# Two units of row spectra ahead of the scan, six inside it in half pieces, and the image loads on other queues

## The diff under test

Two units instead of four are made ahead of the scan (`EARLY`). The other six are made inside it, in 96 half pieces of two channels, one in every third row from row 4 on, behind the second third of the row's convolution and not behind the first. One instruction of ScalarE copies a half piece from both banks. ScalarE makes all copies of row spectra, VectorE none. The sixteen image loads move from ScalarE's queue, eight to SyncE's, behind the spectrum loads, and eight to GpSimd's. VectorE does the image sums in one go, with no spectrum copies between them, and TensorE has no unit left behind the sums' matmuls.

```diff
     VCH = 8
     VR = 128
     UNITS = 2 * (H // VR)
-    EARLY = 4
+    EARLY = 2
     VSLOTS = 4
 
-    PIECE_ROW, PIECE_STEP = 8, 11
+    PIECE_ROW, PIECE_STEP = 4, 3
     T_AHEAD, Y_AHEAD = 3, 5
 
     N2 = float(2 * H * W)
...
@@ -229,6 +230,14 @@
                 eng.wait_ge(s, value)
 
 
+        def load_modes(eng, h):
+            for ri in range(2):
+                for i in range(BG):
+                    rows = 64 * h + 32 * ri
+                    src = O_dram[2 * (BG * h + i) + ri].rearrange("kx ky d -> ky kx d")
+                    eng.dma_start(O[rows:rows + 32, i].rearrange("p (kx d) -> p kx d", d=C), src).then_inc(o_in[h], 16)
+
+
         def tile_loaded(n):
             return 16 * HH * (n // 3 + 1)
 
...
@@ -251,11 +260,11 @@
 
         def v_act(n, k):
             if n < EARLY:
-                return 12 * n + [2, 3, 5, 6, 8, 9, 11, 12][k]
-            return 12 * EARLY + 16 * (n - EARLY) + 2 * k + 2
-
-        def v_dve(n, k):
-            return 4 * min(n, EARLY - 1) + ((k + 1) // 2 if n < EARLY else 4)
+                return 16 * n + 2 * k + 2
+            return 16 * n + k + 1
+
+        def v_last(n):
+            return 16 * n + 16
 
 
         FILLS = [0, 1, 2, 3] + [f % 3 for f in range(2 * EARLY - 4)] + [f % 2 for f in range(2 * (UNITS - EARLY))]
...
@@ -268,8 +277,8 @@
 
         def piece_at(t):
             p, rest = divmod(t - PIECE_ROW, PIECE_STEP)
-            if rest == 0 and 0 <= p < 8 * (UNITS - EARLY):
-                return EARLY + p // 8, p % 8
+            if rest == 0 and 0 <= p < 16 * (UNITS - EARLY):
+                return EARLY + p // 16, p % 16
             return None
 
         block = ctx.enter_context(nc.Block())
...
@@ -316,8 +325,7 @@
             def store_row_spectra(n):
                 hb, pp = divmod(n, 2)
                 for x in range(2):
-                    sp.wait_ge(v_copied_act, v_act(n, 7))
-                    sp.wait_ge(v_copied_dve, v_dve(n, 7))
+                    sp.wait_ge(v_copied, v_last(n))
                     dst = V_dram[VR // VCH * hb:VR // VCH * (hb + 1), :, 2 * pp + x].rearrange("n p m -> p n m")
                     sp.dma_start(dst, VS[v_slot(n, x)].rearrange("p (n h) d -> p n (h d)", h=VCH)
                                  ).then_inc(v_stored[v_slot(n, x)], 16)
...
             load_chunk(0)
             load_chunk(1)
             for n in range(2):
...
@@ -362,7 +371,7 @@
                 if t % VCH == 0 and t // VCH + 2 < H // VCH:
                     load_spectra(t // VCH + 2)
                 piece = piece_at(t - 1)
-                if piece is not None and piece[1] == 7:
+                if piece is not None and piece[1] == 15:
                     store_row_spectra(piece[0])
             store_row(H - 1)
             for slot in range(4):
...
@@ -392,6 +401,9 @@
             for b in range(B - 1):
                 turn_modes(pool, b, x_stored, b + 1, xc_in)
 
+            pool.wait_ge(o_stored, 128)
+            load_modes(pool, 0)
+
 
         @block.tensor
         def _(pe):
...
@@ -488,15 +500,15 @@
 
             idft_h = table("idft_h")
 
-            def row_idft(n, k, banks):
+            def row_idft(n, ch, count, banks):
                 hb, pp = divmod(n, 2)
-                for d in range(4):
+                for d in range(count):
                     for x in range(2):
                         for s in range(2):
                             to = 64 * (s ^ x)
                             rows = slice(64 * s, 64 * s + 64)
                             ins = nc.tensor.matmul(ps[banks[x]][to:to + 64, VR * d:VR * (d + 1)],
-                                                   LV[rows, 2 * pp + x, :, 4 * k + d],
+                                                   LV[rows, 2 * pp + x, :, ch + d],
                                                    idft_h[rows, VR * hb:VR * (hb + 1)], start=True, stop=True)
                 ins.then_inc(v_done, 1)
 
...
@@ -505,12 +517,10 @@
                 for k in range(8):
                     turn = 8 * n + k
                     if turn >= 3:
-                        m = divmod(turn - 3, 8)
-                        pe.wait_ge(v_copied_act, v_act(*m))
-                        wait(pe, v_copied_dve, v_dve(*m))
-                    row_idft(n, k, (2 * (turn % 3), 2 * (turn % 3) + 1))
-
-            for n in range(EARLY - 1):
+                        pe.wait_ge(v_copied, v_act(*divmod(turn - 3, 8)))
+                    row_idft(n, 4 * k, 4, (2 * (turn % 3), 2 * (turn % 3) + 1))
+
+            for n in range(EARLY - 1 if EARLY > 2 else EARLY):
                 early_unit(n)
 
             pe.wait_ge(sums_ready, 2)
@@ -523,7 +533,8 @@
                 nc.tensor.matmul(ps[6][:, at], table("power0")[rows], R3[rows, 0:C * BG], start=False, stop=True)
                 ins = nc.tensor.matmul(ps[7][:, at], table("dc")[rows], O[rows, :, 0:C], start=True, stop=True)
                 ins.then_inc(half_summed if h == 0 else sums_done, 1)
-            early_unit(EARLY - 1)
+            if EARLY > 2:
+                early_unit(EARLY - 1)
 
 
             idft_w = table("idft_w")
...
@@ -586,9 +597,10 @@
                                                     start=(m == 0), stop=(m == 2))
                         if m == 2:
                             last.then_inc(conv_done, 1)
-                    if m == 0 and piece_at(t) is not None:
+                    if m == 1 and piece_at(t) is not None:
+                        n, k = piece_at(t)
                         wait(pe, out_done, 2 * (t - 1))
-                        row_idft(*piece_at(t), (6, 7))
+                        row_idft(n, 2 * k, 2, (6, 7))
 
 
             def transpose_r(t, g):
...
@@ -596,7 +608,7 @@
                 if g == 0:
                     wait(pe, out_done, 2 * t)
                     if piece_at(t + 1) is not None:
-                        pe.wait_ge(v_copied_act, v_act(*piece_at(t + 1)))
+                        pe.wait_ge(v_copied, v_act(*piece_at(t + 1)))
                 else:
                     pe.wait_ge(rt_first, t + 1)
                 pe.sem_inc(rt_begun, 1)
@@ -612,8 +624,7 @@
                                                        ident[rows, rows])
                 last.then_inc(rt_first if g == 0 else rt_done, 1)
 
-            pe.wait_ge(v_copied_act, v_act(EARLY - 1, 7))
-            pe.wait_ge(v_copied_dve, v_dve(EARLY - 1, 7))
+            pe.wait_ge(v_copied, v_last(EARLY - 1))
             for n in range(Y_AHEAD):
                 column_idft(n)
                 if n >= Y_AHEAD - T_AHEAD:
...
@@ -661,26 +672,23 @@
                 act.wait_ge(mix_done, e + 1)
                 nc.scalar.activation(O_part[:, BANK * e:BANK * (e + 1)], ps[e % 4][:, :], ACT.Copy).then_inc(o_copied, 1)
 
-            act.wait_ge(o_stored, 128)
-            for h in range(2):
-                for ri in range(2):
-                    for i in range(BG):
-                        rows = 64 * h + 32 * ri
-                        src = O_dram[2 * (BG * h + i) + ri].rearrange("kx ky d -> ky kx d")
-                        act.dma_start(O[rows:rows + 32, i].rearrange("p (kx d) -> p kx d", d=C), src).then_inc(o_in, 16)
-
-            def copy_piece(n, k, x, bank):
-                if k == 0:
-                    wait(act, v_stored[v_slot(n, x)], v_saved(n, x) - 16)
-                act.wait_ge(v_done, 8 * n + k + 1)
-                nc.scalar.activation(VS[v_slot(n, x)][:, :, 4 * k:4 * k + 4],
-                                     ps[bank][:, :].rearrange("p (d h) -> p h d", d=4), ACT.Copy).then_inc(v_copied_act, 1)
-
             for n in range(EARLY):
                 for k in range(8):
+                    act.wait_ge(v_done, 8 * n + k + 1)
                     for x in range(2):
-                        if not (x == 1 and k % 2 == 1):
-                            copy_piece(n, k, x, 2 * ((8 * n + k) % 3) + x)
+                        if k == 0:
+                            wait(act, v_stored[v_slot(n, x)], v_saved(n, x) - 16)
+                        nc.scalar.activation(VS[v_slot(n, x)][:, :, 4 * k:4 * k + 4],
+                                             ps[2 * ((8 * n + k) % 3) + x][:, :].rearrange("p (d h) -> p h d", d=4),
+                                             ACT.Copy).then_inc(v_copied, 1)
+
+            def copy_half_piece(n, k):
+                if k == 0:
+                    for x in range(2):
+                        wait(act, v_stored[v_slot(n, x)], v_saved(n, x) - 16)
+                act.wait_ge(v_done, 8 * EARLY + 16 * (n - EARLY) + k + 1)
+                bank = psum[:, 6 * BANK:8 * BANK].rearrange("p (x d h) -> p x d h", x=2, d=4)[:, :, 0:2]
+                nc.scalar.activation(VS_pair[:, :, 2 * k:2 * k + 2], bank, ACT.Copy).then_inc(v_copied, 1)
 
             act.wait_ge(var_ready, 2)
...
@@ -721,8 +729,7 @@
 
             for t in range(H):
                 if piece_at(t) is not None:
-                    for x in range(2):
-                        copy_piece(*piece_at(t), x, 6 + x)
```

(44 more changed lines are left out.)

## The computation

```python
def gn(v, G=16, eps=1e-5):                    # statistics over rows, columns and the 2 channels of a group
    g = v.reshape(B, H, W, G, C // G)
    m = mean(g, (1, 2, 4)); s = var(g, (1, 2, 4))
    return ((g - m) / sqrt(s + eps)).reshape(v.shape)

# layer 0
xf = rfft2(gn(x), axes=(1, 2))
out_low = einsum("bxyc,xycd->bxyd", xf[:, :32, :32, :], W)
x = x + irfft2(pad(out_low), s=(512, 512), axes=(1, 2))

# layer 1, a scan over the rows
def step(carry, row):
    r = relu(conv_row(row + carry) + b)       # 5 taps along the row, 32 channels to 32
    return r, r
_, rows = scan(step, zeros, rows_of(gn(x)))
out = x + rows
```

## Where the time went without the edit

| | us |
|---|---|
| median of three runs (lowest to highest) | 3443.91 (3438.91 to 3451.39) |
| the profiled execution's own time | 3439.27 |
| its span | 3437.5 |
| TensorE busy in the span | 3225.1 (94%) |
| VectorE busy | 2497.2 (73%) |
| ScalarE busy | 2000.6 (58%) |
| first matmul of the first row spectrum starts at | 807.74 |
| first convolution of the scan starts at | 909.67 |

### Its profile

One profiled execution on the slowest core, in us unless ns is written; L12 is line 12 of the kernel. 1 busy time (PEld: TensorE's weight loads), 2 busy tenths in 40 slices (PEclk: granted clock), 3 DMA queues, 4 the chain that ended last, 5 costly groups with the idle time before them and its releaser, 6 DMA issues.

```text
span 3437.5 us, 104674 instructions
## 1 busy us (share of the span) xinstructions
PE 3225.1 (94%) x43798; PEld 1675.1 (49%) x43798; DVE 2497.2 (73%) x4717; ACT 2000.6 (58%) x3972; POOL 48.7 (1%) x92
## 2 busy tenths in 40 slices
PE   6999999953799999999999999999999999999998
PEld 2333333333455555555555555555555555555555
DVE  4666566612678877888887878778888788888887
ACT  5666666612366665666665666656666566666665
POOL 1000000000000000000000000000000000000000
PEclk9999999966799999999999999999999999999999
DMA  9999999838778878888888888898888988888886
GB/s 404 419 405 406 409 409 407 341 58 176 233 219 231 228 219 252 249 230 233 226 253 242 230 228 233 237 253 229 235 227 236 266 230 237 237 234 225 238 241 180
DMA packets 1209310, 897.42 MB, mean 261 GB/s; under 512 B 81936, under 2 KB 1165328, under 8 KB 1175952
## 3 DMA queue, kind: packets, MB, share of 16 engines
q1 hardware_dynamic: 1186832, 884.35, 83.9%
q10 hardware_dynamic: 18896, 2.62, 0.6%
q0 software_dynamic: 3120, 3.76, 0.4%
HBM read 584.43 MB, written 306.18 MB: 259 GB/s over the span
## 4 chain that ended last, share of the span: by engine, by line
PE 86%; DMA 8%; DVE 2%; issue 2%; ACTq 1%; SPq 1%; ACT 0%; DVEq 0%
PE ps L585 38%; PE ps L544 15%; PE ps L611 9%; PE ps L411 9%; DMA arena<-in_x_dram 7%; PE ps L564 7%; PE ps L434 2%; PE ps L498 2%; ACTq L670 1%; PE ps L422 1%; PE ps L484 1%; SPq L287 1%; DVE arena L854 0%; DMA modes_out<-arena 0%; DVE arena L850 0%
## 5 line engine op out<-in xcount | busy, mean ns | idle before, releaser
L585 PE MATMUL ps<-arena,conv_w 64*64 64x512 f32 x12288 | 1439.7, 591 | 9.3 <-issue 9.3
L694 ACT ACTIVATE arena<-ps,bias 128x512 f32<-128x512 f32 x1024 | 703.0, 688 | 935.2 <-PE ps L585 876.2
L933 DVE SCALAR_TENSOR_TENSOR arena<-ps,neg_bias,arena 128x512 f32<-128x512 f32 x1022 | 767.2, 751 | 467.1 <-PE ps L585 412.6
L585 PEld LDWEIGHTS ps<-arena,conv_w 64*64 64x64 f32 x12288 | 508.9, 133 | 603.9 <-issue 541.7
L945 DVE TENSOR_TENSOR arena<-ps,arena 128x512 f32<-128x512 f32 x1024 | 655.3, 682 | 15.4 <-PE ps L611 15.3
L544 PE MATMUL ps<-arena,tables 64*64 64x256 f32 x8192 | 568.2, 392 | 19.0 <-DVE arena L923 17.0
L648 ACT ACTIVATE arena<-arena 128x512 f32<-128x512 f32 x640 | 408.8, 645 | 248.0 <-DMA arena<-in_x_dram 248.0
L611 PEld LDWEIGHTS ps<-tables,arena 64*128 64x128 f32 x8192 | 336.8, 138 | 424.7 <-issue 424.5
L411 PE MATMUL ps<-arena,tables 128*64 128x512 f32 x2048 | 487.7, 615 | 54.1 <-DMA arena<-in_x_dram 53.9
L711 ACT ACTIVATE arena<-ps,norm 128x256 f32<-128x256 f32 x1024 | 492.4, 568 | 2.8 <-PE ps L564 2.8
L611 PE MATMUL ps<-tables,arena 64*128 64x64 f32 x8192 | 450.7, 229 | 7.5 <-issue 5.5
(11 more groups left out here) (68 smaller groups left out, 849.3 us busy)
## 6 DMA issues: line engine op xcount, KB each, us to landing
arena<-in_x_dram SPq DMA_DIRECT2D x256, 1024.0 KB, 16.1
arena<-in_x_dram SPq DMA_DIRECT2D x512, 512.0 KB, 6.6
out_dram<-arena SPq DMA_DIRECT2D x256, 512.0 KB, 6.3
out_dram<-arena SPq DMA_DIRECT2D x512, 256.0 KB, 4.0
row_spectra<-arena SPq DMA_DIRECT2D x16, 2048.0 KB, 13.2
arena<-row_spectra SPq DMA_DIRECT2D x64, 512.0 KB, 3.9
arena<-in_L_conv_W_dram SPq DMA_DIRECT2D x128, 32.0 KB, 2.0
arena<-modes_out SPq DMA_DIRECT2D x32, 128.0 KB, 8.8
```

The source lines that it names most:

```text
L585: last = nc.tensor.matmul(ps[4 + g][to:to + 64, :], conv[rows, m, :], moving(g, m)[rows], start=(m == 0), stop=(m == 2))
L694: nc.scalar.activation(r[g][t % 2], ps[4 + g][:, :], ACT.Relu, bias=bias[:, 0:1]).then_inc(r_done, 1)
L933: nc.vector.scalar_tensor_tensor(u[g][:, :, :, 1:P + 1], ps[4 + g][:, :].rearrange("p (a q j) -> p a q j", a=2, q=2), neg_bias[:, 0:1], gx ...
```

## On the chip

Change in run time: +3.0%.

The changed kernel takes 3546.97 us (3545.48 to 3548.30), beside 3445.31 us of the kernel before in the same measurement: a ratio of 1.0295, with an interval of 1.0276 to 1.0315. It is 102 us slower, where 3439 us was forecast, about 5 us faster than the 3443.91 us that the forecast started from.

The account below looks back on a forecast made before the run. The prediction saw waiting on ScalarE's image-load issue and VectorE's image sums before the scan, and TensorE as the bound inside it. It summed -26 + 18.6 + 3 to about -4 us, predicting 3439 us, range 3428 to 3453 us.

Parts of the forecast that it names:

- The scan begins about 26 us earlier: Ahead of the scan: freed ScalarE, earlier image sums and less work behind them start the scan about 26 us earlier.
- 828 foreseen: Ahead of the scan: the image loads, sharing queues with the spectrum loads, were expected to land at about 828 us.
- 28 foreseen: Ahead of the scan: four images, each of two products and two reductions, cost about 28 us with the gaps.
- 856 foreseen: Ahead of the scan: the image sums were expected to end near 856 us instead of 874.0 us.
- The early unit that went from it: Behind the image sums: one whole early unit, 5.6 us of TensorE, disappears, along with four copies on VectorE.
- 18.6 us more of matmuls in the scan: In the scan: 96 halves take 55.7 us where 32 whole pieces took 37.1 us, so 18.6 us more.
- 0.58 us: In the scan: the matmul price of each half piece, 55.7 us for all 96.
- The half's copy takes about 0.6 us and ends almost when the transposes want the banks; 0.03 us each, 3 us: In the scan: the later half's copy of about 0.6 us barely delays the transposes, 0.03 us each, 3 us in all.
- The side that it named as strongest, 3459 us: GpSimd's image loads land late, at 845 us, and every half piece stalls 0.1 us: about 3459 us; slower by over 0.3%: 0.14.

## Review

### Why the prediction was wrong

The main cause of the 102 us is the form of the pieces in the scan: 96 half pieces, one in every third row, behind the second third of the convolution, copied by one slow instruction. With six units in the scan but in 48 whole pieces, one in every sixth row behind the first third and copied as in the kernel before, and all else as changed, the kernel took 3443.86 us and not 3546.97 us. Those are 5.0 and 101.7 us more than the kernel before beside each, so 97 us are the half form's. The largest part of it, and one that the prediction did not have at all, is the wait for the stores of a full unit: eleven rows between two units instead of three brought 46 us with the slow copy and 50 us with the quick one (3537.38 to 3487.04 us). The steps in the length of the scan (first convolution to the end of the span):

| scan of | us | step |
|---|---|---|
| the kernel before | 2527.8 | |
| six units, whole pieces | 2561.6 | +33.8 two more units in the scan |
| six units, halves, quick copy (channels innermost), eleven rows between units | 2599.2 | +37.6 the halves and their place |
| the same with the slow copy | 2615.3 | +16.1 the copy's order |
| the changed kernel | 2664.5 | +49.2 three rows between units |

Against these 136.7 us stand 28.8 us won ahead of the scan. The split of the last two steps goes by the order in which they are taken: with three rows between units the quick copy shortens the scan by 3.6 us only (to 2660.9 us), and the free rows then by 61.7 us. Each length is that of one execution, whose time lies up to some 6 us from the median of its kernel, so steps are known to several us and not better.

**"The scan begins about 26 us earlier": right.** It begins 28.8 us earlier. The image loads landed by 826.98 us (828 foreseen), four images of sums took 27 us (28 foreseen), and they ended at 854.1 us (856 foreseen), 19.9 us earlier than before. The path from there to the first convolution is 8.9 us shorter. The early unit that went from it was read as 5.6 us, which is its share of the chain; its matmuls took 9.65 us in the kernel before.

**"18.6 us more of matmuls in the scan": right in kind, too small as the price of two units.** Six units in whole pieces lengthened the scan by 33.8 us, 15 us more than their matmuls. Each unit in the scan also brings a store of 4 MB, behind which one load of x can come late: in the kernel before TensorE waits for such a load four times, 10.9 us in sum, once for each unit of its scan. The prediction took the stores for free. With six whole units that wait did not grow (8.4 us in five waits), so it is not the 15 us. What grew there is TensorE's waits for nothing that the profile names, from 18.5 to 32.1 us. A half piece also costs its row 0.65 us without any stall and not 0.58 us.

**"The half's copy takes about 0.6 us and ends almost when the transposes want the banks; 0.03 us each, 3 us": wrong, and the term that was missed by most.** The 0.6 us was taken from copies that write four neighbours at a time. The merged copy walks channel by channel and writes single elements 128 bytes apart: 1046 ns. With the channels innermost the same elements took 617 ns. The copy also starts a third of a row later than before, so 0.86 us of convolution was left to hide it. TensorE stood about 0.5 us behind each of 90 copies, and a row with a half piece cost 1.08 us more than a plain one, where 0.58 us plus 0.03 us had been put. With the half piece one third earlier and the slow copy, the kernel took 3521.16 us; with the quick copy in the late place, 3537.38 us. Either edit takes the 0.43 us off the row (5.39 us instead of 5.82 us), 41 us over 96 rows, and of these 26 and 10 us reached the time: waits for nothing that the profile names grew from 13.7 to 24.7 and 34.2 us, and TensorE's busy time for the same matmuls by 18 and 17 us. With eleven rows between units the quick copy was worth 14 us (3501.4 to 3487.04 us).

The Trainium skill, page "SBUF — State Buffer", section "Specifications (TRN2)", gives cachelines of 16 bytes that need at least two hits each for full bandwidth. By that rule runs of one float32 are slow and runs of two and four are not; the measured 1046, 617 and about 600 ns agree, for writes of ScalarE from PSUM.

**Not in the prediction at all, and the largest single cost: the ring of two buffers.** All units in the scan go to the same two slots of `VS`. Eleven rows (some 52 us) lay between the last piece of a unit and the first of the next, and the stores had time to land. Three rows are 14 us, and a store is issued behind the row's other transfers and lands about 14 us later. ScalarE waited 89.0 us over five changes of unit, and TensorE behind it (84 us of its 131.1 us). In such a wait the granted clock fell to 0.50, and the stages behind it took 3.5 us instead of 2.2 us. With five rows between units, in a kernel with four units of half pieces in the scan, ScalarE still waited 20.0 us over three changes; with six rows, in the one with six units in whole pieces, it did not wait. Eight free rows after each unit took that wait away whole and brought the time to 3501.4 us, 46 us less, although TensorE's stall behind the copy had fallen by 81 us. The other 35 us came back, mostly as late loads of x behind the same stores (26.1 us of TensorE in six waits, against 3.5 us) that the changed kernel had hidden in its longer waits, and as waits for nothing named (22.0 us against 13.7 us).

**The side that it named as strongest, 3459 us, had the right place and the wrong size:** it put 0.1 us of stall on each half piece, and late image loads beside it, which did not happen.

**What the halves cost beyond copy and stores** (37.6 us) is accounted for only in part. The two kernels compared are the one with halves, the quick copy and eleven rows between units, and the one with six units in whole pieces. A half piece with no stall behind the copy costs its row 0.66 us (1106.61 to 1112.01 us beside a plain row of 4.74 us), so two cost 1.32 us where a whole one costs 1.16 us (1106.45 to 1112.35 us): 8 us over the scan. Waits for late x are 23.4 us against 8.4 us, 15 us more. TensorE's gaps that nothing in the profile ends are about 7 us more. The rest, some 8 us, stays open; the granted clock, 0.99 from 950 us on against 1.00, may hold part of it. Why the loads of x are later with halves was not tried. Nor was a kernel with halves, the quick copy and free rows that has them behind the first third, so the place of the half piece is not parted from its size in these 37.6 us.

### What to carry to other kernels

Before work is spread into smaller pieces inside a loop that TensorE bounds, three things are priced for one small piece in its new place: its copy by the written order of elements and not only their number, the work that is left to hide it, and the time until the buffer it writes is stored, against the rows between two units. Two smaller pieces were no cheaper here than one large one, even when every visible stall was gone. A wait that is removed is worth its length only if no later one ends at about the same time: of 81 us less stall 46 us arrived, and of an expected 47 us 10 us by the quicker copy and 26 us by the earlier place. A buffer's reuse is priced in rows: three and five rows between two units were too few here for a 4 MB store, six and eleven were enough.

### What the runs showed of the hardware

**ScalarE's write order.** One instruction of 128 x 512 float32 from two PSUM banks took 1046 ns when each write was a single element 128 bytes from the last, and 617 ns in runs of two. The reads are strided in the quick form and consecutive in the slow one, so the written side decides.

**TensorE stops in mid-stream just behind packets of its instruction queue.** In the kernel with the channels innermost in the copy and three rows between units, the chain has a stop in the midst of a convolution, where the program has no wait, and slow matmuls behind it:

```profile
1109.66 1.72 PE ps L596 x13
1111.38 2.26 issue
1113.64 3.42 PE ps L596 x11
1117.06 0.53 PE ps L623 x6
```
